# The clamp of the sums of squares in the local layers: from a scalar_tensor_tensor in place to a tensor_reduce over pairs

**Profiler page.** One profiled execution on the slowest core, in us unless ns is written; L12 is line 12 of the kernel. 1 busy time (PEld: TensorE's weight loads), 2 busy tenths in 40 slices (PEclk: granted clock), 3 DMA queues, 4 the chain that ended last, 5 costly groups with the idle time before them and its releaser, 6 DMA issues.

```text
span 2703.9 us, 46770 instructions
## 1 busy us (share of the span) xinstructions
PE 2181.8 (81%) x17520; PEld 1245.8 (46%) x17520; DVE 2004.4 (74%) x4188; ACT 1437.2 (53%) x2637; POOL 583.7 (22%) x400
## 2 busy tenths in 40 slices
PE   3799589877879959978679977987877995888867
PEld 3567322364647612246455741235564772223646
DVE  4775799678675589867777469967877657997677
ACT  1334278674633438756643425767473342775745
POOL 0062100214043200040406310012312530003040
PEclk9999799989979969989888988998987996999889
DMA  4000200101000020010100021001100003001010
GB/s 149 0 1 1 76 22 9 25 14 30 13 10 1 22 62 18 10 30 5 30 21 1 1 70 26 10 13 24 26 11 17 1 1 83 18 10 30 5 30 20
DMA packets 58920, 63.92 MB, mean 24 GB/s; under 512 B 17136, under 2 KB 44080, under 8 KB 58160
## 3 DMA queue, kind: packets, MB, share of 16 engines
q1 hardware_dynamic: 55480, 57.77, 8.5%
q10 hardware_dynamic: 3192, 2.90, 0.3%
HBM read 25.19 MB, written 15.01 MB: 15 GB/s over the span
## 4 chain that ended last, share of the span: by engine, by line
PE 47%; DVE 29%; ACT 13%; issue 6%; DMA 2%; SPq 2%; POOL 0%; DVEq 0%; ACTq 0%; POOLq 0%
PE PS L1338 44%; DVE arena L1095 10%; ACT arena L705 7%; DVE arena L1193 2%; ACT arena L648 2%; PE PS L1663 1%; DVE s_at L1168 1%; DVE arena L1198 1%; DVE arena L1161 1%; PE PS L1356 1%; DMA tmp<-xf 1%; DVE tmp L1168 1%; DVE arena L1279 1%; SPq L319 1%; ACT tmp L659 1%
## 5 line engine op out<-in xcount | busy, mean ns | idle before, releaser
L1338 PE MATMUL PS<-arena 128*32 128x256 f32 (+4 forms) x10240 | 802.1, 347 | 133.2 <-DVE arena L1095 52.9
L1095 DVE TENSOR_REDUCE arena<-PS 128x1 f32<-128x512 f32 x1024 | 640.2, 687 | 36.3 <-PE PS L1338 36.3
L648 ACT ACTIVATE arena<-PS 128x1024 f32<-128x1024 f32 x512 | 518.0, 1031 | 168.1 <-PE PS L1338 167.1
L1338 PEld LDWEIGHTS PS<-arena 128*32 128x32 f32 (+4 forms) x10240 | 310.6, 122 | 620.3 <-DVE arena L1095 263.5
L600 ACT ACTIVATE arena<-PS 128x512 f32<-128x512 f32 x256 | 150.9, 598 | 244.5 <-PE PS L1338 244.3
L1338 PEld LDWEIGHTS PS<-w2e,arena 128*128 128x128 f32 x2048 | 246.0, 192 | 50.3 <-issue 49.7
L1338 PE MATMUL PS<-w2e,arena 128*128 128x128 f32 x2048 | 247.6, 275 | 0.2
L1058 DVE TENSOR_TENSOR arena<-PS,arena 128x512 f32<-128x512 f32 x128 | 86.3, 689 | 211.5 <-PE PS L1338 211.1
L705 ACT ACTIVATE arena<-PS,arena 128x128 f32<-128x128 f32 x512 | 230.5, 539 | 22.3 <-DVE arena L1229 20.1
L1338 PE MATMUL PS<-wqkv,arena 128*128 128x512 f32 x384 | 185.7, 625 | 24.9 <-ACT arena L687 21.7
L455 POOL TENSOR_TENSOR zz<-zz,arena 128x512 f32<-128x512 f32 x104 | 135.4, 1302 | 268.2 <-DVE arena L1058 239.5
(11 more groups left out here) (300 smaller groups left out, 3485.5 us busy)
## 6 DMA issues: line engine op xcount, KB each, us to landing
arena<-arena SPq DMA_DIRECT2D x120, 128.0 KB, 2.3
scr_q<-arena SPq DMA_DIRECT2D x40, 128.0 KB, 2.4
scr_k<-arena SPq DMA_DIRECT2D x40, 128.0 KB, 2.4
arena<-scr_k SPq DMA_DIRECT2D x24, 200.0 KB
arena<-scr_q SPq DMA_DIRECT2D x24, 192.0 KB
x_in<-in_x SPq DMA_DIRECT2D x5, 512.0 KB, 4.0
out_x<-tmp SPq DMA_DIRECT2D x4, 512.0 KB, 3.8
wqkv<-in_wqkv SPq DMA_DIRECT2D x1, 1536.0 KB, 7.3
```

The lines of the kernel that those rows point to most:

```text
L648: act.activation(pb[:, n % 8], pair(2 * (n % 2)), ACT.Exp).then_inc(S["p"], 1)
L1095: dve.tensor_reduce(mxp[:, h % 2, j, t, hf:hf + 1], PS[:, ring_bank("mx", h, n), :], AX, ALU.max)\
L1338: return pe.matmul(o, w, v, start=start, stop=stop, **kw)
```

**Starting point.**

| what | value |
|---|---|
| time, median of 3 runs | 2710.52 us (2709.03 to 2713.8) |
| span of the profiled execution | 2703.9 us |
| busy in the span: PE, DVE, ACT, POOL | 2181.8, 2004.4, 1437.2, 583.7 us |
| busy from 643 to 674 us (31.0 us, rotating tiles of one layer): PE, DVE, ACT, POOL | 19.1, 29.8, 16.1, 20.1 us |
| DVE tensor_reduce, 512 elements a partition, to one | 687 ns mean |
| DVE tensor_reduce, 1024 elements a partition, to 16 (L1193) | 1212 ns median |
| DVE tensor_tensor, 32 elements a partition, both inputs in SBUF (L1177) | 192 ns median |

**Task.**

```python
def l2norm(t):
    return t / jnp.clip(jnp.linalg.norm(t, axis=-1, keepdims=True), 1e-12)

def _layer(x, wqkv, qs, ksc, wo, ...):        # 1024 tokens, 8 heads of 64
    h = shift_token(x)
    q, k, v = jnp.split(h @ wqkv, 3, axis=-1)
    ...
    q = l2norm(q) * qs
    k = l2norm(k) * ksc
    q, k = rotary_xpos(q, k)
    o = local_attention(q, k, v)              # window 64, looks one window back
    x = x + o @ wo
    ...
```

**Change tried.** The clamp becomes a tensor_reduce with maximum. Its input is a view of pairs: each sum of squares, and the cell at a fixed distance behind it that holds 1e-24. The constant cells are a new array behind the three arrays of the norm, filled once per batch. The clamped sums go into `rqt` and no longer back into `ssq`; the square root goes into `rq`, where the reciprocal is taken in place, and `ssq` serves as the scratch of the Newton step.

```diff
+        ssq_at = used[0]
         ssq = take([T, 2 * HL])
         rq = take([T, 2 * HL])
         rqt = take([T, 2 * HL])
+        floor_at = used[0]
+        floor = take([2, 2 * HL])
+
+        def beside_floor(t):
+
+            at = ssq_at + 2 * HL * t
+            gap = floor_at - at
+            return arena[:, at:at + 2 * gap].rearrange("p (a d) -> p d a", a=2)[:, 0:4 * HL]
...
-                            act.activation(rqt[:, k:k + 2], ssq[:, k:k + 2], ACT.Sqrt).then_inc(S["rq0"], 1)
+                            act.activation(rq[:, k:k + 2], rqt[:, k:k + 2], ACT.Sqrt).then_inc(S["rq0"], 1)
...
+                link(dve.memset(floor, 1e-24))
...
-                        y, v, w = rq[:, k:k + 2], ssq[:, k:k + 2], rqt[:, k:k + 2]
+                        y, v, w = rq[:, k:k + 2], rqt[:, k:k + 2], ssq[:, k:k + 2]
                         dve.wait_ge(S["rq0"], (l * T + k) // 2 + 1)
-                        link(dve.reciprocal(y, w))
+                        link(dve.reciprocal(y, y))
...
-                            v = ssq[:, t - 2:t]
+                            v = rqt[:, t - 2:t].rearrange("p t h -> p (t h)")
                             dve.wait_ge(S["ssq"], u)
-                            dve.scalar_tensor_tensor(v, v, 1e-24, v, ALU.max, ALU.max).then_inc(S["ssq_ok"], 1)
+                            dve.tensor_reduce(v, beside_floor(t - 2), AX, ALU.max)\
+                                .then_inc(S["ssq_ok"], 1)
```

**Forecast.** VectorE was taken to set the pace in the rotation of q and k, busy 29.8 of 31.0 us. Saving 4 us a layer, 32 over eight layers, less nothing for four memsets, gave 2679 us, range 2664 to 2698.

**Outcome.** Faster: a run takes 1.5% less time than it did.

| | before | after |
|---|---|---|
| time, median of 4 runs each | 2709.78 us (2705.07 to 2713.8) | 2670.2 us (2665.43 to 2675.32) |
| span of the profiled execution | 2703.9 us | 2667.9 us |
| clamps, 32 in all, time on VectorE | 53.9 us | 7.1 us |

The ratio is 0.9845, with a 95% interval of 0.9822 to 0.9868: faster by 39.6 us.

A forecast was written before the change was run, and what follows sets the result against it.

The forecast's parts named there:

- The clamp waits for GpSimd and hardly works.: Rotation of q and k in a local layer: a clamp's 1.25 to 2.25 us is nearly all waiting for GpSimd's addition.
- The reduce runs beside GpSimd, in about 0.23 us.: The new clamp, a tensor_reduce of 64 elements, runs while GpSimd works; the table's reduces extrapolate to about 0.23 us.
- A layer's four clamps give back 6.2 us of VectorE's time.: Per local layer, the two fast clamps give back 1.1 us each and the two slow ones 2.0, together 6.2.
- Only 4 us a layer come through: Behind slow clamps TensorE's next products end half to one microsecond before VectorE asks; 4 us a layer, 32 over eight.
- The two-array instructions of the inverse don't run into GpSimd's additions: Inverse square root on VectorE, now earlier: GpSimd waits for the inverse before its scaling, which keeps them apart.
- That two-array instructions are the ones that wait: Assumed for VectorE: instructions reading two arrays wait for GpSimd's additions, one addition being 2.35 us.
- the way to slower: Inverse's two-array instructions wait one 2.35 us addition in each of 32 inverses: 75 us against 50 saved, 2736 us; slower 0.02.

**Why the prediction was right, and where its terms missed.**

The main cause is settled: the 32 clamps of the kernel before spent 53.9 us on VectorE, of which all but about 6 us (32 times 0.19) was waiting for GpSimd's additions; the reduce takes 7.1 us and doesn't wait. With the old operation writing into the new array the kernel took 2709.6 us, as before; with the old clamp untouched and GpSimd merely held until it was done, 2669.3 us. The kernel after took 2670.2.

The prediction's steps one by one:

- *The clamp waits for GpSimd and hardly works.* Right. It was read from ends that stood 0.05 us behind the end of GpSimd's addition, and holding GpSimd back brought the same instruction to 0.19 us in the 24 places where it kept the two apart.
- *The reduce runs beside GpSimd, in about 0.23 us.* Right: 0.221 us in the median and 0.225 at most, also in the middle of an addition.
- *A layer's four clamps give back 6.2 us of VectorE's time.* They gave 5.85: (53.9 - 7.1) / 8. The third clamp of a layer was taken for as long as the second, 2.25 us, and was 2.0 in seven layers and 1.3 in one.
- *Only 4 us a layer come through: TensorE's products for the next tile would end only half a microsecond to one before VectorE asked for them, so neither slow clamp could give more than that.* This term was too small. The stages became 5.3 us shorter a layer (381.3 to 338.6 us over eight), and the measured time 4.95 (39.6 / 8).

  Behind the third clamp of a layer the reading was wrong from the start: in the kernel before, the products of tile 7 had ended 1.9 us before VectorE began on them in seven of the eight layers (663.86 and 665.79 us in the second layer of the first batch), as much as this clamp had to give. Behind the second clamp it held, 0.6 to 0.7 us in six layers (654.95 and 655.58), but these products did not stay as they were: they took 4.05 us at a mean granted clock of 0.68 of full speed before and 2.74 us at full speed after, and the step from tile 4 to 5 fell from 5.74 to 3.71 us, the whole wait. ScalarE's square root and copies, and TensorE's products for tile 6 behind them, moved forward with the clamp, so the step from tile 5 to 6 stayed (4.69 and 4.75 us).

  In the first layers the step from tile 4 to 5 was 4.0 us; VectorE sat idle there for 0.2 us with no releaser in the profile, when the products had been done for 0.6 us, so TensorE was no limit there either. The prediction moved VectorE forward and left the other engines, and TensorE's clock, as they were. The 2679 us so stood 9 us above the measured 2670.2.
- *The two-array instructions of the inverse don't run into GpSimd's additions, since GpSimd waits for the inverse.* Right for three inverses of a layer. The fourth, after the last clamp, now comes earlier and meets GpSimd's scaling: its middle product (L1188) waits for it, and the 32 of these products took 12.3 us instead of 6.1. It is not on the chain of waits to the end of the stage: GpSimd's scaling for tile 6 stands 0.49 us idle for this inverse, and is done 0.7 us before TensorE turns to that tile (671.83 and 672.55 us).
- *That two-array instructions are the ones that wait*, which the way to slower took for granted, is true but too narrow: a tensor_scalar from one array took up to 2.23 us too, and with it the kernel took 2712.4 us.

TensorE's products for the tiles 5 and 7 in the second layer of the first batch, in the kernel before:

```profile
650.90 4.05 PE L1338 MATMUL PS<-wqkv,arena 128*128 128x512 f32 x6
...
661.12 2.74 PE L1338 MATMUL PS<-wqkv,arena 128*128 128x512 f32 x6
```

And for tile 5 in the kernel after:

```profile
650.91 2.74 PE L1350 MATMUL PS<-wqkv,arena 128*128 128x512 f32 x6
```

The timeline of the kernel after at the fourth inverse of that layer, where the product ends at 670.35, 0.05 us behind GpSimd's scaling:

```profile
669.26 1.04 POOL L497 TENSOR_TENSOR xT<-xT,arena 128x512 f32<-128x512 f32 x1
669.38 0.97 DVE L1188 TENSOR_TENSOR arena<-arena 128x32 f32<-128x32 f32 x1
```

On which operations wait, the trace can be read beside the Trainium skill, "SBUF — State Buffer", section "Who interferes with whom": VectorE and GpSimd share a pair of ports to SBUF that one instruction holds to its end; operations with two SBUF inputs can contend with GpSimd's reads, tensor_scalar in its faster modes can too, and tensor_reduce on this chip never does. The runs agree in what waited and what didn't: 1.32 us for the scalar_tensor_tensor, 1.31 for the tensor_scalar and 0.22 for the reduce, medians, at the same place in the program. Whether the tensor_scalar ran in such a mode no run here shows.

**What to carry to other kernels.**

A short VectorE instruction that takes many times its usual time, and ends together with a GpSimd instruction, is most likely waiting; all 32 clamps of the kernel before ended 0.04 to 0.05 us behind one. The profile books that wait as busy time, so the busy share (96% here) doesn't show it and the ends do. It can be removed on either side: by an operation that runs beside GpSimd (2670.2 us), or by holding GpSimd's work, where it has slack, until the short instruction is through (2669.3 us). When such a wait goes, move every engine that waited behind it forward before deciding which one limits the next step, and look at the clock at which TensorE ran there: at full speed the same products took 2.74 us instead of 4.05.

**What the runs showed of the hardware that was not expected.**

- A tensor_scalar that reads one array of 32 elements a partition waited for GpSimd just as an instruction with two inputs did: 1.24 to 2.23 us instead of the 0.18 us that tensor_scalars of this size take elsewhere in the kernel where they are fastest.
- TensorE's granted clock moved with the change. Over the second layer of the first batch the mean rose from 0.82 to 0.88 of full speed (full speed is the 2.4 GHz level, half of it the 1.2 GHz one), and PE was busy 262.5 us before and 251.4 after in the eight stages, for the same products.
- Part of it is gain: the six products of tile 5 took 3.9 to 4.4 us in six of the eight layers before, and 2.74 us, at full speed, in all eight after. TensorE stood idle for 2.2 us ahead of that tile's work before and for 1.1 after. Idle time of that length doesn't settle it: in the first layer of the first batch before, it was 2.1 us and the clock stayed at full speed.
- Part of it is loss: at tile 2 of the second layer of the first batch the products were granted full speed before and 0.64 on average after. Its six products took 4.54 us instead of 2.84, and VectorE waited 2.71 us for them instead of 1.01. Ahead of them TensorE had done the same in both kernels, six products in 2.74 us and then 2.19 us idle, at full clock. It happened in two of the four second layers after, in none before, and in three with the old clamp and GpSimd held back; why in those and not in the others was not tried.

The stretch of tile 2's products in the kernel before (columns as for the stretches above):

```profile
637.60:640.60 3.00, 2.92 (x7) 1.43 (x8) 1.99 (x4) 1.53 (x3) 3.00 (x2) 1.00 0.40 87
```

And in the kernel after:

```profile
637.40:642.10 4.70, 4.64 (x7) 2.03 (x8) 1.99 (x4) 1.51 (x3) 3.58 (x2) 0.64 0.50 110
```
